# Storing the last base rows between the fourth and the fifth load of expert rows, and issuing two counting transfers before the last root

## The chip, the cores and the metric

The kernel runs on one core of one Trainium2 chip. The metric is the device time of one execution, in microseconds. The engines are named as in the profile: PE is TensorE, DVE is VectorE, ACT is ScalarE, POOL is GpSimd, SP is SyncE. SP and POOL also issue transfers (DMAs); a transfer that takes its row addresses from a list in memory is called indirect and is issued by POOL.

## The reference, cut to what matters

The input is 32 graphs of 512 nodes with 256 features, and an adjacency matrix for each. One layer is computed:

```python
x = x + gnn(layernorm(x), adj, ...)      # masked attention inside each graph, relu(att @ v @ Wo + bo)
x = x + ffn(layernorm(x), ...)           # 8 experts, 2 chosen per row
# ffn on the rows of all graphs (N = 16384, D = 256):
#   out = tokens
#   rw, re = top_k(softmax(tokens @ router_w.T), 2);  rw = rw / rw.sum()
#   for e in range(8):
#       h = gelu(tokens @ w1[e] + b1[e]);  y = h @ w2[e] + b2[e]
#       out = out + combine[:, e:e+1] * y
```

So each row of the result is a base (the attention's output plus its own normalised copy) plus two weighted expert rows. The kernel writes the base to the output in memory and afterwards adds the expert rows to it there.

## The kernel before, in words

There are two stages, and no scheduler: the order of each engine's instructions is the order of the code, and engines meet at semaphores.

**Attention and routing** (lines 303 to 1171) goes over the 32 graphs, software-pipelined, two graphs per turn of a loop. For each graph DVE computes the statistics of the second normalisation (`stats2`), POOL takes the root of the variance and scales the rows (`root("2", ...)` at lines 393 to 400 and `apply2` at lines 402 to 409), PE, ACT and DVE route the rows (`route_in`, `route_logits`, `route_choose`, `finish_routing`), and POOL scatters each row to its two places in a table of expert rows, `rows_dram`, with eight indirect DMAs for each graph (line 430). `base` (line 422, POOL) adds the normalised copy to the residual rows in `x1`, and SP stores the result to the output (line 333, for the last graph line 1242). Behind the last graph DVE makes a table of blocks from the counts: 135 blocks of 256 rows of one expert each.

The tail of this stage runs without overlap: `root("2", G - 1)`, `apply2`, `write_ids`, the 16 scatters of the last two graphs and `base(G - 1, 1)` on POOL stand one behind the other, and PE's `route_in(G - 1)` waits for `apply2` and for the counts of the graph before (`ranks_read`).

**Experts** (lines 1174 to 1473) goes over the 135 blocks. There are eight slots (`SLOTS`), used in turn. For each block:

- SP reads the block's first row from a table and loads 256 rows of 272 numbers into `xrow` (line 1236). For the first eight blocks (`FIRST_LOADS`) it also reads for how many scatters it has to wait, so that an early block needn't wait for the last graphs.
- PE transposes the rows (line 1424, 4 instructions), does the first matmul in three split products (`layer1`, 12 instructions) and the second with its bias (`layer2`, 14 instructions): 30 instructions a block. ACT and DVE split and activate between them.
- DVE weighs the result by the gate into `y` (line 1357, two instructions) and, a block ahead, picks the rows' numbers and gates out of `xrow` (lines 1366 and 1367). `pick` waits until the adds of the block that had this slot before are done (`free_again`).
- POOL adds the two halves of `y` to the rows of the output (line 1271, two indirect DMAs with an add). Adds of blocks that may hit the same row wait for each other by the semaphores `added`.

Before POOL's first add two things stand: a wait until all base rows have landed in the output (`base_stored`, line 1253), and a pair of small transfers of 512 bytes each into `first_count`, a buffer that nothing reads (line 1275), whose landing brings the two `added` semaphores to 16, from which all later counts start. On SP the store of the last graph's base rows stands behind the first eight loads.

Of the kernel before, what the change touches and what calls it, by code (L numbers as in the profile page):

```python
# [18 lines left out]
P = 128  # L19
F32 = mybir.dt.float32  # L20
# [13 lines left out]
def build_program(nc, x, adj, wv, bv, wk, bk, wq, bq, wo, bo, router_w, w1, b1, w2, b2, out):  # L34
# [25 lines left out]
    def tiles(rows, g):  # L60

        at = bass.ds(g * N, N) if not isinstance(g, int) else slice(g * N, (g + 1) * N)
        return rows[at, :].rearrange("(t p) d -> p t d", p=P)

    with ExitStack() as whole:
        def sb(stack, name, shape, dt):
            return stack.enter_context(nc.sbuf_tensor(name, shape, dt))

        def sem(name):
            return whole.enter_context(nc.semaphore(name))  # L70
# [6 lines left out]
        ident = sb(whole, "ident", [P, P], F32)  # L77
# [25 lines left out]
        def early(g, n=2):  # L103

            return isinstance(g, int) and g < n

        def wait_apart(eng, what, value):

            eng.wait_ge(what, value)  # L109
            eng.sem_inc(waited_apart, 1)  # L110


        with ExitStack() as ph:
# [140 lines left out]
            id_step = sem("id_step")  # L254

            scattered = [sem(f"scattered{q}") for q in range(2)]

            def rows_of(q, pair):

                return 16 * 2 * T * pair + (16 * (E + 7) if q == 1 else 0)  # L260
# [86 lines left out]
            def gpsimd_attention(pool):  # L347
# [45 lines left out]
                def root(n, g, read):  # L393

                    wait_apart(pool, var_ready[n], g + 1)
                    if not (isinstance(g, int) and g == 0):
                        pool.wait_ge(read, g)
                    pool.tensor_tensor(rstd[n][:], var_eps[n][:], minus_half[:], ALU.pow).then_inc(root_step[n], 1)
                    pool.wait_ge(root_step[n], g + 1)
                    pool.tensor_tensor(norm_bias[n][:], neg_mean[n][:], rstd[n][:], ALU.mult).then_inc(rstd_ready[n], 1)  # L400
# [17 lines left out]
                def base(g, q):  # L418

                    pool.wait_ge(x1_ready, 2 * g + 2)  # L420
                    pool.wait_ge(xn2_ready, g + 1)
                    pool.tensor_tensor(x1[:, q], x1[:, q], rows[:, q, :, 0:D], ALU.add).then_inc(base_ready, 1)

                def scatter(g, q, some=range(T)):
                    wait_apart(pool, id_ready, g + 1)
                    wait_apart(pool, gates_ready, g + 1)
                    wait_apart(pool, slots_ready, g + 1)
                    for t in some:
                        for k in range(2):
                            pool.indirect_dma_start(  # L430
                                rows_dram, bass.IndirectOffsetOnAxis(ap=slot[:, q, k, t:t + 1], axis=0),
                                rows[:, q, t, :], None).then_inc(scattered[q], 16)
# [9 lines left out]
                def graph(g, q, pair, first=False, last=False, load_after=True):  # L442

                    if not early(g):
                        scatter(g - 2, 1 - q, range(EARLY_TILES))
                    if not first:
                        root("2", g - 1, xn2_ready)
                        apply2(g - 1, q, pair)
                    if not early(g):
                        scatter(g - 2, 1 - q, range(EARLY_TILES, T))  # L450
                    if not first:
                        write_ids(g - 1, q, pair)
                        base(g - 1, q)
                    if load_after:
                        root("1", g + 2, xn_ready)
                    if not last:
                        wait_apart(pool, shift_ready, 4 * g + 4)
                        neg_of_mask(g + 1)
# [5 lines left out]
                    graph(2 * i + 1, 0, i)  # L464
                graph(G - 2, 1, G // 2 - 2, load_after=False)
                graph(G - 1, 0, G // 2 - 1, last=True, load_after=False)
                root("2", G - 1, xn2_ready)
                apply2(G - 1, 1, G // 2 - 1)
                write_ids(G - 1, 1, G // 2 - 1)
# [704 lines left out]
        with ExitStack() as ph:  # L1174

            SLOTS = 8
# [25 lines left out]
            h_lo_done = sem("h_lo_done")  # L1202
            ye_psum = sem("ye_psum")
            y_weighed = sem("y_weighed")
            added = [sem(f"added{q}") for q in range(2)]
            first_count = nc.dram_tensor("first_count", [2, P], F32, kind="Internal").ap()

            def expert(eng, j):

# [8 lines left out]
            def adds_done(blocks):  # L1218

                return 16 + ADDS * blocks  # L1220

            def sync_experts(sp):
                sp.wait_ge(table_ready, 2)
                sp.wait_ge(pad_ids_stored, 16)
                sp.wait_ge(id_step, G)

                def load_rows(j, s):
                    at = sp.value_load(first_row[0:1, bass.ds(j, 1)], min_val=0, max_val=DUMMY + (PAD_SETS - 1) * BLOCK)
                    if early(j, FIRST_LOADS):
                        for q in range(2):  # L1230
                            due = sp.value_load(landed[0:1, q, bass.ds(j, 1)], min_val=rows_of(q, MIDDLE // 2), max_val=rows_of(q, G // 2))
                            wait_apart(sp, scattered[q], due)
                    if not early(j, SLOTS):
                        wait_apart(sp, xT_psum, j - SLOTS + 1)
                        wait_apart(sp, picked, j - SLOTS + 1)
                    sp.dma_start(xrow[:, s].rearrange("p t r -> p (t r)"),
                                 rows_dram[bass.ds(at, BLOCK), :].rearrange("(p t) r -> p (t r)", t=TB)).then_inc(xrow_loaded[s], 16)

                for j in range(SLOTS):
                    load_rows(j, j)  # L1240
                sp.wait_ge(base_ready, G)
                sp.dma_start(tiles(out, G - 1), x1[:, 1]).then_inc(base_stored, 16)
                for q in range(2):
                    sp.wait_ge(scattered[q], rows_of(q, G // 2))
                with sp.Fori(1, LOOP) as i:
                    for s in range(SLOTS):
                        load_rows(SLOTS * i + s, s)
                for j in range(SLOTS * LOOP, NBLOCKS):
                    load_rows(j, j % SLOTS)

            def gpsimd_experts(pool):
                pool.wait_ge(table_ready, 4)
                pool.wait_ge(base_stored, 16 * G)
                def pairs_before(s, turn, other):

                    return SLOTS // 4 * turn + ((s // 2 + 1) // 2 if other else s // 4)

                def add_rows(j, s, turn):
                    mine = (s // 2) % 2
                    if not early(j, 1):  # L1260
                        now = pool.value_load(clash[0:1, bass.ds(j, 1)], min_val=0, max_val=ADDS)  # L1261
                        if s % 2 == 1:
                            wait_apart(pool, added[mine], now + adds_done(2 * pairs_before(s, turn, False)))
                        elif not early(j, 2):
                            wait_apart(pool, added[mine], adds_done(2 * pairs_before(s, turn, False)))
                        if not early(j, 2):
                            wait_apart(pool, added[1 - mine], now * 2 + adds_done(2 * pairs_before(s, turn, True) - 2))
                    wait_apart(pool, picked, j + 1)
                    wait_apart(pool, y_weighed, j + 1)
                    for t in range(TB):  # L1270
                        pool.indirect_dma_start(out, bass.IndirectOffsetOnAxis(ap=token[:, s, t:t + 1], axis=0),  # L1271
                                                y[:, s, t, :], None, compute_op=ALU.add).then_inc(added[mine], 16)

                for q in range(2):
                    pool.dma_start(first_count[q:q + 1, :], ident[q:q + 1, :]).then_inc(added[q], 16)
                for q in range(2):
                    pool.wait_ge(added[q], 16)
                for j in range(SLOTS):
                    add_rows(j, j, 0)
                with pool.Fori(1, LOOP) as i:  # L1280
                    for s in range(SLOTS):
                        add_rows(SLOTS * i + s, s, i)
                for j in range(SLOTS * LOOP, NBLOCKS):
                    add_rows(j, j % SLOTS, j // SLOTS)

                for q in range(2):
                    pool.wait_ge(added[q], adds_done(sum((j // 2) % 2 == q for j in range(NBLOCKS))))
# [236 lines left out]
```

## Time and profile before

| | us |
|---|---|
| median of 3 runs | 1537.94 (1537.7 to 1538.48) |
| the profiled execution | 1539.31 |
| its span | 1537.6 |
| PE busy in the span | 1439.2 (94%) |
| POOL busy in the span | 989.1 (64%) |
| DVE busy in the span | 1216.8 (79%) |
| POOL's adds, line 1271, 270 of them | 422.3 busy, 87.5 idle before them |

The profiled execution is 1.71 us longer than its span; all times in the rows are counted from the span's start. Busy shares over the whole span mix the two stages: the first lasts until about 1000 us, and the second is the rest. For a DMA that POOL issues, the busy time in a row is the time in which POOL writes it out, not the time until the data have landed.

### The profile page before, as it was taken

How to read it: one execution, taken by the hardware profiler on the slowest of the kernel's cores; microseconds unless marked ns; L12 is line 12 of the kernel's file. 1: busy time of each engine (PE TensorE's matmuls, PEld its weight loads, DVE VectorE, ACT ScalarE, POOL GpSimd, SP SyncE). 2: the span in 40 equal slices, each digit the busy share in tenths (PEclk: the TensorE clock that was granted, in tenths of full speed). 3: DMA queues.
4: the chain of work that ended last, by engine and by line, in shares of the span. 5: the costliest groups of instructions: out<-in, count | busy, mean ns of one | idle time of the engine just before them, and what ended most of it. 6: DMA issues, size and time to landing. Idle time of an engine off the chain costs nothing. (4 is left out here: it accounts for less than half of the span.)

```text
span 1537.6 us, 38265 instructions
## 1 busy us (share of the span) xinstructions
PE 1439.2 (94%) x9886; PEld 1284.5 (84%) x9887; DVE 1216.8 (79%) x3738; ACT 929.3 (60%) x1939; POOL 989.1 (64%) x951
## 2 busy tenths in 40 slices
PE   5999999999999999999999999499999999999992
PEld 4888888888888888888888888389999999999992
DVE  5789989988988898888888888767766767777661
ACT  4555565655656565555555655367777777777771
POOL 4254665566456546646655654748888888888886
PEclk9999999999999999999999999689999999999996
DMA  8434333433333343343334333278888888898875
GB/s 267 160 113 141 123 112 124 144 112 119 126 137 108 126 140 112 126 137 127 112 132 142 112 115 104 83 166 149 148 144 144 144 141 141 145 147 146 141 112 63
DMA packets 146291, 203.09 MB, mean 132 GB/s; under 512 B 14326, under 2 KB 103306, under 8 KB 146250
## 3 DMA queue, kind: packets, MB, share of 16 engines
q0 software_dynamic: 52560, 75.73, 28.4%
q1 hardware_dynamic: 93508, 126.77, 25.8%
q8 instruction: 15, 0.25, 0.1%
q14 instruction: 24, 0.20, 0.0%
q10 hardware_dynamic: 184, 0.15, 0.0%
HBM read 110.12 MB, written 92.48 MB: 132 GB/s over the span
## 5 line engine op out<-in xcount | busy, mean ns | idle before, releaser
L430 POOL DMA_INDIRECT rows_dram<-rows,slot x256 | 255.4, 998 | 355.7 <-DVE slot L735 277.4
L1271 POOL DMA_INDIRECT out_rows<-y,token x270 | 422.3, 1564 | 87.5 <-issue 44.0
L1408 PE MATMUL bank<-xT_hi,now 128*128 128x256 f32 x540 | 164.3, 304 | 0.0
L538 ACT ACTIVATE prob<-prob,neg_max 128x512 f32<-128x512 f32 x128 | 92.1, 720 | 102.4 <-DVE neg_max L790 102.4
L1408 PE MATMUL bank<-w_hi,h_hi 128*128 x540 | 153.0, 283 | 0.0
L1410 PE MATMUL bank<-xT_hi,now 128*128 128x256 f32 x540 | 152.9, 283 | 0.0
L1409 PE MATMUL bank<-xT_lo,now 128*128 128x256 f32 x540 | 152.5, 282 | 0.0
L1410 PE MATMUL bank<-w_hi,h_lo 128*128 x540 | 152.4, 282 | 0.0
L1409 PE MATMUL bank<-w_lo,h_hi 128*128 x540 | 152.4, 282 | 0.0
L491 ACT ACTIVATE xn<-x_norm,norm_bias,rstd 128x256 f32<-128x256 f32 x128 | 66.6, 591 | 117.4 <-POOL norm_bias L400 117.4
L1366 DVE COPY token<-xrow 128x2 uint32<-128x2 uint32 x135 | 31.7, 235 | 127.3 <-DMA out_rows<-y,token 123.9
L624 DVE TENSOR_TENSOR qk_lo<-bank,qk_hi 128x512 fp32r<-128x512 f32 x128 | 88.1, 688 | 54.9 <-ACT bank L509 54.7
L1312 ACT ACTIVATE h_hi<-bank,b_all 128x256 fp32r<-128x256 f32 x270 | 113.3, 471 | 26.9 <-PE bank L1410 16.9
L1296 ACT CAST xT_hi<-bank 128x512 fp32r<-128x512 f32 x135 | 79.2, 587 | 80.9 <-PE bank L1424 79.0
L1357 DVE TENSOR_SCALAR y<-bank,gate 128x256 f32<-128x256 f32 x270 | 117.0, 475 | 2.3 <-PE bank L1410 2.3
L508 ACT ACTIVATE qk_hi<-bank,bias_qk 128x512 fp32r<-128x512 f32 x128 | 89.3, 698 | 35.8 <-PE bank L998 31.6
L1312 ACT ACTIVATE bank<-bank,b_all 128x256 f32<-128x256 f32 x270 | 109.7, 452 | 0.0
L549 ACT CAST oT_hi<-bank 128x512 fp32r<-128x512 f32 x64 | 37.5, 586 | 116.8 <-PE bank L998 113.2
L1302 ACT CAST now<-w_hi 128x512 fp32r x135 | 83.8, 621 | 39.3 <-issue 25.0
L996 PE MATMUL bank<-qk_hi 128*128 128x512 f32 x256 | 103.6, 405 | 2.1 <-DVE qk_lo L624 2.1
L996 PE MATMUL bank<-w_hi,v_hi 128*128 128x512 f32 x256 | 103.6, 405 | 0.9 <-DVE w_hi L624 0.9
L1376 DVE TENSOR_TENSOR h_lo<-bank,h_hi 128x512 fp32r<-128x512 f32 x135 | 92.6, 686 | 14.7 <-ACT bank L1312 13.5
(217 smaller groups left out, 4949.2 us busy)
## 6 DMA issues: line engine op xcount, KB each, us to landing
xrow<-rows_dram SPq DMA_DIRECT2D x135, 272.0 KB, 3.4
adj_t<-in_adj SPq DMA_DIRECT2D x32, 1024.0 KB, 5.4
x_norm<-in_x SPq DMA_DIRECT2D x32, 512.0 KB, 3.5
x_res<-in_x SPq DMA_DIRECT2D x32, 512.0 KB, 4.0
out_rows<-x SPq DMA_DIRECT2D x32, 512.0 KB, 2.9
out_rows<-y,token POOLq DMA_INDIRECT x270
w_lo<-in_L_ffn_w SPq DMA_DIRECT2D x16, 256.0 KB, 6.4
rows_dram<-rows,slot POOLq DMA_INDIRECT x256, 2.5
```

What stands on the lines that cost most here:

```text
L430: pool.indirect_dma_start(rows_dram, bass.IndirectOffsetOnAxis(ap=slot[:, q, k, t:t + 1], axis=0), rows[:, q, t, :], None).then_inc(scatte ...
L508: act.activation(qk_hi[:, u, :], bank[4 + u][:], ACT.Relu, bias=bias).then_inc(qk_hi_ready, 1)
L538: act.activation(prob[:, t, :], prob[:, t, :], ACT.Exp, bias=neg_max[:, t:t + 1], scale=-1.0, accum_out=row_sum[:, t:t + 1]).then_inc(prob ...
L624: return dve.tensor_tensor(dst, src, hi.bitcast(F32), ALU.subtract)
L996: pe.matmul(dst, a_hi, b_hi, start=start, stop=False)
L1271: pool.indirect_dma_start(out, bass.IndirectOffsetOnAxis(ap=token[:, s, t:t + 1], axis=0), y[:, s, t, :], None, compute_op=ALU.add).then_i ...
L1312: i = act.activation(h_hi[:, s % HSLOTS, c, :] if half else full, full, ACT.Gelu, bias=b1_all[:, bass.ds(e, 1), c:c + 1].rearrange("p o c ...
L1357: i = dve.tensor_scalar(y[:, s, t, :], bank[4 + s % YBANKS][:, t * D:(t + 1) * D], gate[:, s, t:t + 1], None, ALU.mult)
L1376: dve.tensor_tensor(both(h_lo[:, s % HSLOTS]), bank[2 + s % 2][:], both(h_hi[:, s % HSLOTS]).bitcast(F32), ALU.subtract).then_inc(h_lo_don ...
L1408: pe.matmul(dst, a_hi, b_hi, start=start, stop=False)
L1409: pe.matmul(dst, a_hi, b_lo, start=False, stop=False)
L1410: return pe.matmul(dst, a_lo, b_hi, start=False, stop=stop)
```

## The change

SP stores the base rows of the last graph behind the fourth load of expert rows, so that loads 5 to 8 come after the store. POOL issues the two counting transfers into `first_count` behind its work on graph G - 1's attention and in front of `root("2", G - 1)`; before, they stood behind the wait for the base rows. The waits for the counts stay where they were. The semaphores and the buffer are declared earlier for that.

```diff
@@ gpsimd_attention
                 graph(G - 2, 1, G // 2 - 2, load_after=False)
                 graph(G - 1, 0, G // 2 - 1, last=True, load_after=False)
+                for q in range(2):
+                    pool.dma_start(first_count[q:q + 1, :], ident[q:q + 1, :]).then_inc(added[q], 16)
                 root("2", G - 1, xn2_ready)
                 apply2(G - 1, 1, G // 2 - 1)
                 write_ids(G - 1, 1, G // 2 - 1)
@@ sync_experts
-                for j in range(SLOTS):
+                for j in range(SLOTS // 2):
                     load_rows(j, j)
                 sp.wait_ge(base_ready, G)
                 sp.dma_start(tiles(out, G - 1), x1[:, 1]).then_inc(base_stored, 16)
+                for j in range(SLOTS // 2, SLOTS):
+                    load_rows(j, j)
                 for q in range(2):
                     sp.wait_ge(scattered[q], rows_of(q, G // 2))
@@ gpsimd_experts
                 for q in range(2):
-                    pool.dma_start(first_count[q:q + 1, :], ident[q:q + 1, :]).then_inc(added[q], 16)
-                for q in range(2):
                     pool.wait_ge(added[q], 16)
                 for j in range(SLOTS):
                     add_rows(j, j, 0)
```

The order on SP, before, at the end of the first eight loads; `TENSOR_LOAD` reads a number of a table into a register, `x` in the store is `x1`, and `ISA` is a register or semaphore instruction:

```order
L1228 TENSOR_LOAD first_row
L1228 ISA x2
L1231 TENSOR_LOAD landed
L1231 ISA x2
L1231 TENSOR_LOAD landed
L1231 ISA x2
L1236 ISA
L1236 DMA xrow<-rows_dram 128x544
L1242 DMA out_rows<-x 128x4x256
L1245 UNCONDITIONAL_BRANCH
```

This is the eighth load, the store, and the entry of the loop over the later loads. After, at the end of the fourth load (lines are two further down):

```order
L1233 TENSOR_LOAD landed
L1233 ISA x2
L1238 ISA
L1238 DMA xrow<-rows_dram 128x544
L1244 DMA out_rows<-x 128x4x256
L1230 TENSOR_LOAD first_row
L1230 ISA x2
```

The store has moved past four loads, each with three reads of a table.

The order on POOL, before, from the base rows of graph G - 2 to the first adds:

```order
L422 TENSOR_TENSOR x1<-x1,rows 128x1024
L398 TENSOR_TENSOR rstd2<-var_eps2,minus_half 128x4
L400 TENSOR_TENSOR norm_bias2<-neg_mean2,rstd2 128x4
L407 TENSOR_SCALAR rows<-x1,rstd2,norm_bias2 128x256 x4
L414 CAST rows<-id_f 128x4
L416 TENSOR_SCALAR id_f<-id_f 128x4
L430 DMA rows_dram<-rows,slot 134144x272 x16
L422 TENSOR_TENSOR x1<-x1,rows 128x1024
L1275 DMA first_count<-ident 16x1x8 x2
L1271 DMA out_rows<-y,token 17664x256 x2
```

The same piece after:

```order
L424 TENSOR_TENSOR x1<-x1,rows 128x1024
L470 DMA first_count<-ident 16x1x8 x2
L400 TENSOR_TENSOR rstd2<-var_eps2,minus_half 128x4
L402 TENSOR_TENSOR norm_bias2<-neg_mean2,rstd2 128x4
L409 TENSOR_SCALAR rows<-x1,rstd2,norm_bias2 128x256 x4
L416 CAST rows<-id_f 128x4
L418 TENSOR_SCALAR id_f<-id_f 128x4
L432 DMA rows_dram<-rows,slot 134144x272 x16
L424 TENSOR_TENSOR x1<-x1,rows 128x1024
L1275 DMA out_rows<-y,token 17664x256 x2
```

The pair of counting transfers has moved past the root, the scaling, 16 scatters and the last base rows, and nothing stands any more between the last base rows and the first add but waits.

## Rows read from the trace of the kernel before

**Rows 1.** Stretches: busy us (instructions) of PE, PEld, DVE, ACT, POOL; clock; DMA.
```profile
1000.00:1010.00 10.00, 6.96 (x37) 6.39 (x38) 3.29 (x8) 3.76 (x9) 5.24 (x4) 0.63 0.63 175
1030.00:1040.00 10.00, 10.00 (x87) 10.00 (x86) 7.72 (x21) 8.12 (x18) 8.17 (x7) 1.00 0.88 153
1100.00:1200.00 100.00, 97.34 (x807) 95.36 (x806) 69.62 (x186) 73.83 (x162) 83.83 (x54) 1.00 0.89 144
1500.00:1537.00 37.00, 8.55 (x61) 7.85 (x59) 6.67 (x19) 3.69 (x9) 26.25 (x17) 0.62 0.58 64
```

**Rows 2.** The adds' line: durations in ns, and who waited for it.
```profile
L1271 POOL DMA_INDIRECT out_rows<-y,token x270: 1546/1552/1891, 1024.6 to 1529.6; - x135
...
  DVE token L1366: 123.9, 61
```

**Rows 3.** POOL in time: start, us, instruction, idle before it.
```profile
1003.67 2.37 POOL L422 TENSOR_TENSOR x<-x,rows 128x1024 f32<-128x1024 f32 x1
1020.21 1.11 POOL L1275 DMA_DIRECT2D first_count<-ident  x2 [14.17 <-DMA out_rows<-x]
1024.58 1.89 POOL L1271 DMA_INDIRECT out_rows<-y,token  x1 [3.26 <-DVE y L1357]
...
1028.72 1.55 POOL L1271 DMA_INDIRECT out_rows<-y,token  x1 [0.30 <-DMA out_rows<-y,token]
...
1032.42 1.55 POOL L1271 DMA_INDIRECT out_rows<-y,token  x1 [0.30 <-issue]
...
1529.58 1.55 POOL L1271 DMA_INDIRECT out_rows<-y,token  x1 [0.30 <-issue]
```

**Rows 4.** SP's DMAs in time, then the store's landing and the loads' group.
```profile
1000.43 0.35 SPq L1236 DMA_DIRECT2D xrow<-rows_dram  x1
...
1005.30 0.33 SPq L1236 DMA_DIRECT2D xrow<-rows_dram  x1
...
1015.41 0.43 SPq L1242 DMA_DIRECT2D out_rows<-x  x1
...
DMA to landing us min/median/max: 4.2/4.2/4.2
...
xrow<-rows_dram SPq DMA_DIRECT2D x135, 272.0 KB, 3.4
```

**Rows 5.** DVE's weighing of blocks 0 to 2, and PE's transposes of block 4.
```profile
1012.06 0.87 DVE L1357 TENSOR_SCALAR y<-bank,gate 128x256 f32<-128x256 f32 x2
...
1015.97 0.87 DVE L1357 TENSOR_SCALAR y<-bank,gate 128x256 f32<-128x256 f32 x2
...
1020.09 0.87 DVE L1357 TENSOR_SCALAR y<-bank,gate 128x256 f32<-128x256 f32 x2
...
1018.67 0.60 PE L1424 MATMUL bank<-ident,xrow 128*128 128x128 f32 x4
```

**Rows 6.** POOL, DVE and PE in time around the last root and the scatters.
```profile
972.36 2.34 POOL L422 TENSOR_TENSOR x<-x,rows 128x1024 f32<-128x1024 f32 x1
974.98 1.04 POOL L398 TENSOR_TENSOR rstd<-var_eps,minus_half 128x4 f32<-128x4 f32 x1 [0.28 <-DVE var_eps L638]
976.53 2.17 POOL L407 TENSOR_SCALAR rows<-x,rstd,norm_bias 128x256 f32<-128x256 f32 x4 [0.24 <-POOL norm_bias L400]
980.56 1.31 POOL L430 DMA_INDIRECT rows_dram<-rows,slot  x1 [1.32 <-DVE slot L735]
...
996.85 3.02 POOL L430 DMA_INDIRECT rows_dram<-rows,slot  x1 [0.30 <-issue]
...
978.88 0.16 DVE L724 TENSOR_TENSOR carry<-carry,bank 128x8 f32<-128x8 f32 x1
979.56 0.17 DVE L735 CAST slot<-slot_f 128x8 uint32<-128x8 f32 x1
996.56 2.48 DVE L880 TENSOR_TENSOR w_lo<-w_lo,w_hi 128x512 fp32r<-128x512 f32 x4
...
979.10 1.97 PE L1020 MATMUL bank<-ident,rows 128*128 128x128 f32 x8 [1.38 <-DVE carry L724]
```

More of the change, by code:

```diff
@@ L256, in build_program @@
             scattered = [sem(f"scattered{q}") for q in range(2)]
+            added = [sem(f"added{q}") for q in range(2)]
+            first_count = nc.dram_tensor("first_count", [2, P], F32, kind="Internal").ap()
             def rows_of(q, pair):
@@ L1204, in build_program @@
             y_weighed = sem("y_weighed")
-            added = [sem(f"added{q}") for q in range(2)]
-            first_count = nc.dram_tensor("first_count", [2, P], F32, kind="Internal").ap()
             def expert(eng, j):
```

## The prediction, made before the changed kernel was run

> **What bounds the kernel now.** I read the busy times by stretch first, then the adds' own line, then POOL, SP and DVE in order of time around 1000 us.
>
> The expert stage looks bound by PE, which is busy 97% of it. It isn't. A block costs PE 30 instructions. Between 1030 and 1040 us PE issued 87, so a block took 10 / (87/30) = 3.45 us; between 1100 and 1200 us it issued 807, which is 3.72 us a block, at the same granted clock of 1.00 [rows 1]. Something slows PE by 0.27 us a block, and the adds' line names it: DVE's pick waited for adds 61 times, 123.9 us in all [rows 2]. POOL issues an add in 1.55 us and the next 0.30 us later, so two adds, one block, last 3.70 us (1028.72 to 1032.42) [rows 3]. From the first add at 1024.58 to the last at 1529.58 there are 269 steps in 505.00 us, 1.877 each: POOL works through without a gap that matters. PE is nearly done when POOL is not: of the last 37 us it is busy 8.55, POOL 26.25 [rows 1]. So the span is
>
> 1024.58 (first add) + 505.00 (269 steps) + 1.55 (last add) + 6.47 (landing and end) = 1537.60,
>
> and the run of the profile is 1.71 more, 1539.31. The median of the runs shown is 1537.94, 1.37 below the profiled one; what I take off the span I take off that median.
>
> So the end follows the start of the adds, as long as data for them are there. What holds the first add? POOL finishes the last base rows at 1003.67 + 2.37 = 1006.04, then waits 14.17 us for SP's store [rows 3]. SP issues it only at 1015.41, behind eight loads, and it lands 4.2 us later [rows 4], at 1019.6; 0.60 us after that POOL issues the counting pair (1020.21 to 1021.32), waits for its landing, and the first add starts at 1024.58 [rows 3]. The first block's data were weighed at 1012.06 + 0.87 = 1012.93 [rows 5]: 11.65 us unused.
>
> **The change part by part.**
>
> *The store.* The fourth load is issued at 1005.30 [rows 4], and the base rows are ready at 1006.04, so SP waits there about 0.4 us and issues the store at about 1006.1, 9.3 us earlier. With the landing of before it is in at 1010.3. Its price: loads 5 to 8 come later. The loads stand 2.4 us apart (1000.43 to 1005.30 are two steps), of which 0.35 is the DMA itself, so SP spends about 2 us on reading tables for each. Load 5 comes at 1006.1 + 0.43 + 2.0 + the delay worked out below, near 1009.3. With the loads' 3.4 us to landing it is there at 1012.7; PE asks for it at 1018.67 [rows 4, 5]. That gap of 6 us covers the cost, which I take as nothing; if the cover went, each late microsecond would be one on block 4's data, for which POOL has about 1.5 us to spare by then (below).
>
> *The counting pair.* Behind the base wait it goes, with its landing: POOL then needs only the wait's own delay. In the new place it stands between the base rows of graph G - 2, which end at 972.36 + 2.34 = 974.70, and the root, which began at 974.98, being held until then by DVE's variance [rows 6]. The pair took 1.11 us on POOL [rows 3]. With the 0.24 us of idle time that the row of the scaling shows between two such instructions it runs from 974.94 to 976.05, and the root begins then: 1.07 us late. Behind the root stand the scaling, which ended at 976.53 + 2.17 = 978.70, and PE's transposes, which began at 979.10 because they waited for DVE's count until 978.88 + 0.16 = 979.04 [rows 6]. That is 0.34 us of cover, so PE starts 1.07 - 0.34 = 0.73 us late. From there ACT, PE and DVE follow each other to the table of blocks and to the first load without a gap, so everything behind shifts by 0.73 us: the first load, the weighed blocks, the last scatters, the last base rows (1006.8) and the store (1006.9, landed 1011.1). The scatters in between cover nothing: the first waits for DVE's slots anyway. The lower end for this cost is 0, if the pair is taken up in the root's own idle time; the upper end stands with the rivals.
>
> *What is late next.* After the change the base rows are in at 1011.1, and the first weighed block comes at 1012.93 + 0.73 = 1013.66: POOL waits for data, not for the store. From a release by DVE to an indirect DMA took 0.83 us (slots done at 979.56 + 0.17 = 979.73, scatter at 980.56) [rows 6]. The lower bound is the 0.06 us from DVE's count to PE's transposes (979.04 to 979.10); I take 0.83, the same kind of instruction behind the same kind of wait. The first add then starts at 1014.49 instead of 1024.58.
>
> *Does POOL then starve?* From the first add, block 1 began 4.14 us later (1028.72) and block 2 7.84 us later (1032.42) [rows 3]. POOL would reach block 1 at 1018.63 and block 2 at 1022.33. Block 1 is there at 1015.97 + 0.87 + 0.73 + 0.83 = 1018.40. Block 2 is there at 1020.09 + 0.87 + 0.73 + 0.83 = 1022.52 [rows 5], 0.19 us too late: POOL waits that long. From then on PE gains 0.27 us a block on POOL, and block 4 has some 1.5 us to spare. So block 2 starts at 1022.52 instead of 1032.42, and all adds behind it shift by 9.90 us.
>
> **Sum:** 1537.6 - 9.9 = 1527.7 for the span, 1529.4 for a run like the profiled one, and 1537.94 - 9.9 = **1528.0** for the median. By parts it does not add up: the store alone would move the first add by 9.3 us (it would land at 1010.3, and the 4.97 us with the pair follow); the pair alone would move it by some 3.4 (store 0.73 later, landed at 1020.3, add 0.83 behind). Together they reach the data, which is 9.9.
>
> Own range: with a release of 0.06 us and no shift in front, block 2 starts at 1021.02, a gain of 11.4; with 1.1 us of shift in front and half a microsecond of starving it is about 9. So 1526.5 to 1529.
>
> **Rivals.**
>
> *The counting pair gets stuck.* DVE works on small tiles while the pair is written. One scatter, at 996.85, took 3.02 us, where the one at 980.56 took 1.31, while DVE worked through four subtractions (996.56 to 999.04) [rows 6]. If the pair took that long instead of 1.11, it would cost 1.91 us more, in front of everything: the gain falls to 8.0, the time is 1529.9. Against it: none of DVE's work there is such a subtraction on 512 columns. The Trainium skill's page "SBUF — State Buffer", section "SBUF: two separate sides", says that GpSimd can't write descriptors while a DVE copy holds the port pair that both share. By that rule the adds too should suffer under DVE's copies, and the scatter at 996.85 looks like it; the adds' median of 1552 ns, close to their minimum of 1546 [rows 2], shows that most don't.
>
> *The store lands late.* It now meets the loads and the last scatters; the DMA share between 1000 and 1010 us was 0.63 [rows 1]. If its landing doubles to 8.4 us it is in at 1015.3, the first add starts at 1016.1, block 2 at 1024.0: a gain of 8.5, 1529.5. Up to 6.7 us of landing costs nothing.
>
> *The change does nothing.* If PE set the end, the earlier adds would only wait for data later: 1537.9. For it speaks PE's 97%; against it PE's idle tail and DVE's 123.9 us.
>
> *Slower.* PE now runs ahead for longer, so loads and adds share the DMA engines at the full rate for most of the stage, not for its first 40 us. If that stretched adds to their longest (1891 ns against 1552 [rows 2]) the price is 0.339 us each; from 29 such adds the gain of 9.9 is gone, and with one in four (67) the time is 1528.0 + 22.9 = 1551. Against it: between 1028.72 and 1032.42 POOL kept its 1.85 us a step with PE at full rate, and the DMA share there, 0.88, is that of the slowed stretch, 0.89 [rows 1, 3].
>
> **Chances.** The forecast, gain of 9 to 11.4: 0.75. The stuck pair: 0.09. The late store: 0.07. Nothing: 0.04. Slower: 0.05. What a measurement can tell from no change is about 0.2%, 3.1 us. Faster is the sum of the first three, 0.91; same 0.04; slower 0.05. The range reaches over the two smaller gains: 1526.5 to 1530.6.
>
> **What would show it.** In the changed profile: SP's store at about 1006.9; the root at about 976.05 and PE's transposes behind it at 979.8; the first add near 1014.5, released by DVE's weighing and not by the store or the counts; block 2's first add near 1022.5; the last add near 1519.6, with the same 6.5 us behind it. DVE's wait for adds should shrink much, since PE's lead on POOL grows only by 0.27 us a block from nearly none. It is wrong if POOL idles before adds beyond block 3, if the adds' mean step leaves 1.87 to 1.89 us, or if the first add is released by the store.

## The result, and the profile after

The changed kernel took 1530.47 us (median of 5 runs, 1528.34 to 1531.08), the kernel before 1538.48 (5 runs, 1537.7 to 1539.07). The ratio is 0.9944, with a 95% interval of 0.9931 to 0.9956: 8.6 us less, between 6.8 and 10.6; the two medians differ by 8.0. The forecast was 9.9 us. Timed again later, beside the kernel before, the changed kernel gave 0.9942 (0.9928 to 0.9956).

In the profiled execution, whose span is 1529.4 us, the front of the expert stage came out near the forecast, and about two of the ten microseconds were lost behind it. First POOL of the changed kernel in order of time: start, us, instruction, idle before it and what ended it (line 424 is the last graphs' base rows, 470 the counting pair, 400 the root, 409 the scaling, 1275 the adds).

```profile
972.34 2.34 POOL L424 TENSOR_TENSOR x<-x,rows 128x1024 f32<-128x1024 f32 x1
974.63 1.13 POOL L470 DMA_DIRECT2D first_count<-ident  x2
975.77 1.05 POOL L400 TENSOR_TENSOR rstd<-var_eps,minus_half 128x4 f32<-128x4 f32 x1
...
1004.05 2.38 POOL L424 TENSOR_TENSOR x<-x,rows 128x1024 f32<-128x1024 f32 x1
1014.75 1.63 POOL L1275 DMA_INDIRECT out_rows<-y,token  x1 [8.32 <-DVE y L1359]
1016.68 1.56 POOL L1275 DMA_INDIRECT out_rows<-y,token  x1 [0.30 <-issue]
1018.55 1.55 POOL L1275 DMA_INDIRECT out_rows<-y,token  x1 [0.30 <-issue]
...
1022.29 1.55 POOL L1275 DMA_INDIRECT out_rows<-y,token  x1 [0.30 <-issue]
...
1521.37 1.55 POOL L1275 DMA_INDIRECT out_rows<-y,token  x1 [0.30 <-issue]
```

The first add starts at 1014.75 where it was 1024.58, and it is released by DVE's weighing, not by the store [rows 3]. Block 2 starts at 1022.29 instead of 1032.42, 10.13 us earlier. The last add starts at 1521.37 instead of 1529.58, only 8.21 us earlier. Behind it lie 1.55 us and a tail of 6.48, as before (6.47). So between block 2 and the last add the same 265 steps took 499.08 us and not 497.16: 1.92 us were given back there.

SP's store, PE's transposes behind the root and DVE's weighing of blocks 0 and 2 in the same profile, in order of time; they answer to [rows 4 to 6].

```profile
979.69 0.66 PE L1024 MATMUL bank<-ident,rows 128*128 128x128 f32 x2 [2.16 <-POOL rows L409]
998.50 0.36 SPq L1238 DMA_DIRECT2D xrow<-rows_dram  x1
1005.72 0.33 SPq L1238 DMA_DIRECT2D xrow<-rows_dram  x1
1006.46 0.40 SPq L1244 DMA_DIRECT2D out_rows<-x  x1
...
1013.06 0.87 DVE L1359 TENSOR_SCALAR y<-bank,gate 128x256 f32<-128x256 f32 x2
...
1020.10 0.87 DVE L1359 TENSOR_SCALAR y<-bank,gate 128x256 f32<-128x256 f32 x2
```

The store's own line gives 3.5 us to landing, so it is in at 1009.96, almost 5 us before the first add starts. PE's transposes now wait for POOL's scaling (line 409) and not for DVE's count.

Two of the stretches of [rows 1], of the changed kernel: us, busy time (instructions) of PE, PEld, DVE, ACT and POOL, granted clock, DMA share, GB/s.

```profile
1030.00:1040.00 10.00, 10.00 (x88) 10.00 (x86) 8.13 (x21) 7.71 (x18) 8.48 (x6) 1.00 0.94 154
1100.00:1200.00 100.00, 100.00 (x854) 100.00 (x853) 78.85 (x200) 77.88 (x171) 83.84 (x54) 1.00 0.90 148
```

The adds' line of the changed kernel (shortest, median and longest in ns), and who waited for it; then its group on the page (busy us, mean ns, idle us before):

```profile
L1275 POOL DMA_INDIRECT out_rows<-y,token x270: 1549/1553/1820, 1014.8 to 1521.4; - x135
...
  DVE token L1368: 82.7, 45
```

```profile
L1275 POOL DMA_INDIRECT out_rows<-y,token x270 | 424.4, 1572 | 92.1 <-issue 45.7
```

PE now runs unhindered far longer: 854 instructions between 1100 and 1200 us, where it had been 807. DVE's waits for adds fell from 123.9 to 82.7 us. Yet POOL's adds last 424.4 us instead of the 422.3 of the table above, a mean of 1572 ns where 422.3 / 270 is 1564, with a median that did not move. So a few adds got longer. Counted in POOL's order of time, 22 of before's 270 adds lasted over 1.57 us, and 36 of the changed kernel's; what they took above 1.55 us adds up to 3.55 and 5.42 us. Of that, 0.43 and 0.11 us lie ahead of block 2. Behind it, up to the start of the last add, the adds took 416.52 us where they had taken 414.14, and the pauses between them 82.56 where they had been 83.01: 2.38 more and 0.45 less are the 1.92 us.

### The profile page after: what moved, and what is told of

It is laid out like the page before. It is cut to its first block and busy times, and to the rows that moved or that the text cites. A ratio compares the mean times of both kernels' runs of the same rounds, so it can differ in the third digit from the quotient of the medians.

```text
span 1529.4 us, 38265 instructions
## 1 busy us (share of the span) xinstructions
PE 1433.9 (94%) x9886; PEld 1283.1 (84%) x9887; DVE 1224.5 (80%) x3738; ACT 929.6 (61%) x1939; POOL 991.8 (65%) x951
## 5 line engine op out<-in xcount | busy, mean ns | idle before, releaser
L1275 POOL DMA_INDIRECT out_rows<-y,token x270 | 424.4, 1572 | 92.1 <-issue 45.7
L1368 DVE COPY token<-xrow 128x2 uint32<-128x2 uint32 x135 | 31.1, 230 | 95.4 <-DMA out_rows<-y,token 82.7
```

## The experiments

Where do the long adds come from? Laid beside DVE's order of time, every long add of both profiles overlaps one kind of instruction, DVE's copy of the low half of an expert's first matrix (line 1350 before, 1352 after; 512 columns, 0.43 us, once a block), and only in two places: the copy starts between 0.31 us before the add and the add's start (14 of 22, and 23 of 36), or 1.07 to 1.22 us behind it (8, and 13). (The add with 0.31 is POOL's first, which took 1.63 us or more in every profile, whatever stood beside it.) Two long adds of the changed kernel and DVE's copies there, then an add that has a copy in its middle and isn't longer, then an add beside which it is the copy that is longer:

```profile
1039.12 1.82 POOL L1275 DMA_INDIRECT out_rows<-y,token  x1 [0.30 <-issue]
1039.10 0.42 DVE L1352 CAST now<-w_lo 128x512 fp32r x1
...
1052.39 1.66 POOL L1275 DMA_INDIRECT out_rows<-y,token  x1 [0.30 <-DMA out_rows<-y,token]
1053.55 0.42 DVE L1352 CAST now<-w_lo 128x512 fp32r x1
...
1031.70 1.55 POOL L1275 DMA_INDIRECT out_rows<-y,token  x1 [0.30 <-DVE y L1359]
1032.09 0.42 DVE L1352 CAST now<-w_lo 128x512 fp32r x1
...
1225.25 1.55 POOL L1275 DMA_INDIRECT out_rows<-y,token  x1 [0.30 <-issue]
1225.85 0.68 DVE L1352 CAST now<-w_lo 128x512 fp32r x1
```

My theory: POOL's adds set the end, so the time follows the start of the first add and the sum of the adds' lengths; the lengths vary with where copies happen to fall. The rivals: transfers crowd while PE runs ahead; the counting pair is what held the first add; the store's landing still sets it.

### Which part of the change did it

The store alone (the changed kernel with the pair put back):

```diff
-                for q in range(2):
-                    pool.dma_start(first_count[q:q + 1, :], ident[q:q + 1, :]).then_inc(added[q], 16)
                 root("2", G - 1, xn2_ready)
...
+                for q in range(2):
+                    pool.dma_start(first_count[q:q + 1, :], ident[q:q + 1, :]).then_inc(added[q], 16)
                 for q in range(2):
                     pool.wait_ge(added[q], 16)
```

> The store alone is moved; the counting pair stays behind the base wait. Theory (POOL's adds set the end, so the time follows the start of the first add): no shift in front, store at about 1006.1, landed 1009.6 to 1010.3, then 4.97 us with the pair and its landing, first add at 1014.6 to 1015.3, 9.3 to 10 us earlier than before; less 0 to 2 us for adds that are longer than before's. 1528 to 1531, the same as the whole change within a microsecond. Rival (the whole change needed both parts, since the pair's landing held the first add): a gain of about 4, 1534.

Measured: 1529.58 us where the kernel before took 1540.54 on that chip, ratio 0.9933 (0.992 to 0.9947). The first add came at 1013.66, a microsecond earlier than forecast for this case.

The pair alone (the changed kernel with the store put back):

```diff
-                for j in range(SLOTS // 2):
+                for j in range(SLOTS):
                     load_rows(j, j)
                 sp.wait_ge(base_ready, G)
                 sp.dma_start(tiles(out, G - 1), x1[:, 1]).then_inc(base_stored, 16)
-                for j in range(SLOTS // 2, SLOTS):
-                    load_rows(j, j)
```

> The counting pair alone is moved; the store stays behind the eighth load. Theory: the store comes 0.4 us later than before (1015.8), lands at 1020.0, the first add follows by 0.8 at 1020.8 instead of 1024.58: a gain of 3.8, 1534 to 1535. Rival (the pair does not matter, the store does): no gain, 1538.

Measured: 1537.27 against 1540.54, ratio 0.9981 (0.9972 to 0.999), 2.9 us where 3.8 had been forecast. The first add came at 1021.03.

The pair far in front, with the store moved as in the change:

```diff
                 store_padding()
+                for q in range(2):
+                    pool.dma_start(first_count[q:q + 1, :], ident[q:q + 1, :]).then_inc(added[q], 16)
...
-                for q in range(2):
-                    pool.dma_start(first_count[q:q + 1, :], ident[q:q + 1, :]).then_inc(added[q], 16)
                 root("2", G - 1, xn2_ready)
```

> The whole change, but the counting pair is issued behind the padding stores near 39 us, where POOL idles, and not in front of the last root. Theory: the shift of 0.4 to 0.6 us in front goes, weighed data and first add come at about 1014.3 instead of 1014.75; 0.4 us less than the changed kernel, 1530.0. Rival (the pair's place costs nothing, or the prediction's 0.73): 0 or 0.7 less.

Measured: 1530.68, ratio 0.994 (0.9926 to 0.9953). The first add came at 1013.66; the time can't be told from that of the changed kernel.

The store behind the sixth load:

```diff
-                for j in range(SLOTS // 2):
+                for j in range(6):
                     load_rows(j, j)
...
-                for j in range(SLOTS // 2, SLOTS):
+                for j in range(6, SLOTS):
                     load_rows(j, j)
```

> The changed kernel with the store behind the sixth load of expert rows instead of the fourth. Theory (the first add waits for weighed data, and the store has about 4 us to spare): store at 1010.8 instead of 1006.46, landed at 1014.3 to 1015.0, first add at 1015.1 to 1015.8, so 4.3 us of delay cost only 0.4 to 1.1 us: 1530.9 to 1531.6. Rival (the store's landing still sets the first add): 4.3 us more, 1534.8.

Measured: 1531.18, ratio 0.9941 (0.9927 to 0.9954), not the 1534.8 of a store that still sets the first add; from the changed kernel's ratio it can't be told. SP, DVE and POOL of this kernel in order of time:

```profile
1011.58 0.44 SPq L1244 DMA_DIRECT2D out_rows<-x  x1
...
1013.76 0.87 DVE L1359 TENSOR_SCALAR y<-bank,gate 128x256 f32<-128x256 f32 x2
1016.58 1.63 POOL L1275 DMA_INDIRECT out_rows<-y,token  x1 [9.36 <-DVE gate L1369]
```

Its line gives the store 4.1 us, so it lands at 1015.68; block 0 is weighed at 1014.63: now the store is the later one, and the add follows it by 0.90 (the row names DVE's pick as the releaser; a wait for several is put down to one of them). Attention ended later in this execution: the base rows of graph G - 2 began at 973.09 and not at 972.34. Less these 0.75 us, and one profile against one, the store came 4.37 us later than in the changed kernel and the first add 1.08. So some 3.3 us of a later issue cost nothing, and the rest came through: the place behind the fourth load has that to spare, the one behind the sixth is a microsecond too late.

Since attention's end moves from one execution to the next by a microsecond either way, the front is compared from the start of graph G - 2's base rows (line 422 or 424, at 972.36 before). All times in us behind it, one profile each:

| kernel | root | PE's transposes | first load | first add |
|---|---|---|---|---|
| before | 2.62 | 6.74 | 25.71 | 52.22 |
| before, again | 2.61 | 6.74 | 25.72 | 52.04 |
| the pair alone | 3.45 | 7.38 | 26.21 | 48.59 |
| the store alone | 2.62 | 6.75 | 25.50 | 41.46 |
| store, and pair near 39 us | 2.61 | 6.74 | 25.72 | 41.71 |
| the change | 3.43 | 7.35 | 26.16 | 42.41 |
| the change, again | 3.43 | 7.35 | 26.17 | 41.87 |

With the pair in front of the root, the root comes 0.82 us later, PE's transposes 0.61, the first load 0.45: the shift is there, each time, and shrinks on its way. Once the store is moved, it buys nothing: the store alone starts the adds at least as early. Why, its profile shows (POOL; line 1277 is the pair, 1273 the adds):

```profile
1009.58 1.11 POOL L1277 DMA_DIRECT2D first_count<-ident  x2 [3.93 <-DMA out_rows<-x]
1013.66 1.66 POOL L1273 DMA_INDIRECT out_rows<-y,token  x1 [2.97 <-DVE y L1359]
...
1011.91 0.87 DVE L1359 TENSOR_SCALAR y<-bank,gate 128x256 f32<-128x256 f32 x2
```

The base rows landed after 3.3 us and not 4.2, the pair is issued at 1009.58, and 4.08 us later the first add starts. Block 0 was weighed at 1011.91 + 0.87 = 1012.78, and 0.83 us behind that is 1013.61: the counts and the data come in at the same time.

### Where the two microseconds went

The copy replaced, in the changed kernel, by a multiply that also writes a sum:

```diff
-                    dve.tensor_copy(now1[:, s % 2, 1], w12_lo[:, bass.ds(e, 1), 0, :].bitcast(F32).rearrange("p o n -> p (o n)")).then_inc(now1_lo, 1)
+                    dve.tensor_scalar(now1[:, s % 2, 1], w12_lo[:, bass.ds(e, 1), 0, :].bitcast(F32).rearrange("p o n -> p (o n)"), 1.0, 0.0,
+                                      ALU.mult, ALU.add, accum_out=copy_sum[:, s % 2:s % 2 + 1]).then_inc(now1_lo, 1)
```

> The changed kernel; DVE's copy of the low half of the first expert matrix (one a block, from on-chip memory to on-chip memory, 512 columns, 0.43 us) becomes a multiply by 1 that also writes a sum, which should run at half the copy's speed, about 0.6 us. Theory (of the 9.9 us, 1.9 were given back because 36 adds instead of 22 were longer than 1.57 us, each where that copy started close to its start or 1.1 to 1.2 us behind it: the two hold each other up): no add or hardly one over 1.57 us, from block 2 to the last add about 494 us instead of 499.1; 5 us less than the changed kernel, ratio to before about 0.991. Rival (adds are longer because transfers crowd while PE runs ahead): 30 or more long adds as before, 499 us, ratio 0.994.

Measured: 1524.88 against 1539.45 on that chip, ratio 0.9907 (0.9892 to 0.9923). A stretch of this kernel, its adds' line, and DVE's new instruction with the reading of its sum:

```profile
1100.00:1200.00 100.00, 100.00 (x851) 100.00 (x851) 85.33 (x229) 78.03 (x172) 83.75 (x54) 1.00 0.90 149
```

```profile
L1276 POOL DMA_INDIRECT out_rows<-y,token x270: 1549/1553/1630, 1014.5 to 1516.2; - x135
```

```profile
1031.84 0.68 DVE L1353 TENSOR_SCALAR_CACHE_REDUCE now<-w_lo 128x512 fp32r x1
1032.44 0.09 DVE L1353 DVE_READ_ACCUMULATOR now<-w_lo 128x1 f32 x1
```

PE runs ahead as much (851 instructions) and the DMA share is the same 0.90, and still only one add is left above 1.57 us, POOL's first. Nor is it that the new instruction misses the two places: leaving the first add out, 35 adds have it start 0.02 to 0.23 us before them or 1.07 to 1.22 us behind their start, and none is long; of the changed kernel's adds, 38 have the copy there, and 35 are long. So crowding isn't the cause. DVE's instruction takes 0.68 us for 0.43, and the kernel is faster for it.

The same replacement in the kernel before:

> The kernel before with the same replacement of the copy. Theory: the 22 long adds (3.55 us) go, from block 2 to the last add 494 us instead of 497.2; 3.5 us less, ratio 0.9977; against the changed kernel with the replacement the full 10 us of the earlier start show. Rival (crowding): 22 long adds, no gain.

Measured: 1535.83, ratio 0.9978 (0.9969 to 0.9987), two long adds. The two kernels without the copy stand 10.95 us apart (1535.83 and 1524.88, same chip; by the intervals of the ratios each of the two is uncertain by 1.4 to 2.4 us).

The copy twice:

```diff
-                    dve.tensor_copy(now1[:, s % 2, 1], w12_lo[:, bass.ds(e, 1), 0, :].bitcast(F32).rearrange("p o n -> p (o n)")).then_inc(now1_lo, 1)
+                    dve.tensor_copy(now1[:, s % 2, 1], w12_lo[:, bass.ds(e, 1), 0, :].bitcast(F32).rearrange("p o n -> p (o n)"))
+                    dve.tensor_copy(copy_again[:, s % 2], w12_lo[:, bass.ds(e, 1), 0, :].bitcast(F32).rearrange("p o n -> p (o n)")).then_inc(now1_lo, 1)
```

> The changed kernel with the copy done twice, the second time into a buffer that nothing reads. Theory (copies and adds hold each other up): about twice as many long adds, 60 to 75, and 5 us more than the changed kernel, from block 2 to the last add 503 to 505 us, ratio to before about 0.997. Rival (crowding, or chance of the execution): 30 to 40 long adds, 499 us, ratio 0.994.

Measured: 1537.05, ratio 0.9983 (0.9974 to 0.9992); the adds' line reads:

```profile
L1276 POOL DMA_INDIRECT out_rows<-y,token x270: 1549/1554/1959, 1014.1 to 1527.5; - x135
```

84 adds were long, by 12.3 us together; nearly the whole gain of the change is gone through one more copy a block, though the first add started at 1014.13. Twice as many copies more than doubled the long adds, and went beyond the 60 to 75 that were forecast.

The kernel before once more, and the changed kernel once more:

> The kernel before once more, for a second profile. Theory that the number of long adds hangs on how copies and adds happen to fall in an execution: not 22 but somewhere between 20 and 40, and the time from block 2 to the last add moves with it (497.2 at 3.55 us of excess, 499.1 at 5.4). Rival (before has fewer since DVE waits for adds from 1060 us on, in step with them): 20 to 24 again. Ratio 1.0 in both.

> The changed kernel again, for a second profile beside the others. Theory (the front is fixed, the number of long adds is chance): block 2 at 1022.3 again within half a microsecond, between 20 and 45 long adds, ratio to before between 0.993 and 0.9956 as far as both kernels have about as many. Rival (the changed kernel has more long adds than before by its making): 36 or more again, and a ratio nearer to 0.995.

Measured: before again 1540.05, ratio 1.0004 (0.9995 to 1.0013); the changed kernel again 1530.37, ratio 0.9942 (0.9928 to 0.9956). Its block 2 came at 1020.57 and not within half a microsecond of 1022.3: attention ended 1.25 us earlier in that execution, and the first add came 0.54 us sooner behind it. The table below has the long adds of the profiles so far (over 1.57 us; their excess over 1.55 us), and the time from block 2's first add to the last add:

| kernel | long adds | excess, us | block 2 to last, us |
|---|---|---|---|
| before | 22 | 3.55 | 497.16 |
| before, again | 40 | 5.92 | 499.32 |
| the change | 36 | 5.42 | 499.08 |
| the change, again | 30 | 4.38 | 498.15 |
| the store alone | 30 | 4.61 | 498.21 |
| the pair alone | 36 | 5.14 | 499.10 |
| store, and pair near 39 us | 33 | 5.02 | 499.19 |
| store behind the sixth load | 33 | 4.31 | 497.95 |
| the change, copy replaced | 1 | 0.08 | 494.20 |
| before, copy replaced | 2 | 0.13 | 494.26 |
| the change, copy twice | 84 | 12.30 | 505.79 |

The time follows the excess down the whole table, to within a microsecond. In the eight profiles with one copy a block, every long add behind POOL's first two has a copy that starts 0.02 to 0.27 us before it (152 adds) or 1.07 to 1.26 us behind its start (97). And the kernel before, with nothing changed, had 22 long adds in one execution and 40 in another: the one from which I predicted was a lucky one in its adds, though not as a whole (it took 1539.31 us, above its kernel's median). That the change itself brings more long adds isn't seen: the seven other profiles with one copy a block have 30 to 40, and the most are those of before's second.

### Which version is best

All with the copy replaced, on one chip: the pair near 39 us, the pair back behind the base wait, and both parts as in the change.

> Store behind the fourth load, counting pair issued near 39 us, and the copy replaced as in the fifth run. Theory (the pair in front of the last root delays everything behind it, and with it the first add, by 0.4 to 1.1 us; without long adds that is no longer hidden): first add at about 1013.7 instead of 1014.5, 494.2 us from block 2 to the last add, 0.8 us less than the fifth run, ratio to before 0.990. Rival (the pair's place costs nothing): equal to the fifth run, 0.9907.

> Store behind the fourth load, counting pair back behind the base wait, and the copy replaced. Theory (the store alone does the whole work: the pair's landing, about 4.1 us behind the base rows, comes as late as the first weighed data, and the front isn't delayed): first add at 1013.7, as with the pair at the start, ratio 0.990. Rival (both parts are needed): first add 1 us later than with the pair at the start, 0.9907 or more.

> The fifth run again, beside the two others on one chip: both parts as in the change, copy replaced. First add at 1014.5, 494.2 us from block 2 to the last add, ratio 0.9907 in both theories; it is what the other two are compared with.

Measured, against 1539.46 for the kernel before: 1525.40, ratio 0.9909 (0.9895 to 0.9923); 1524.17, 0.9899 (0.9883 to 0.9914); 1525.04, 0.9904 (0.9888 to 0.992). First adds, counted as in the table of the front, at 41.84, 41.47 and 41.72; long adds, 1, 2 and 1. In front of the root the pair delays the first load again, 26.18 us against 25.74 and 25.73, but the first adds don't follow it: from the first load to block 0's weighing it took 14.40 us with the pair near 39 us and 13.85 with both parts as in the change. So the 0.8 us that the pair's place was forecast to gain is not shown. All three beat both kernels, and none can be told from the others. Leaving the pair where it was is the simplest.

## Why the prediction was right or wrong

*What bounds the kernel:* right. The end followed the start of the adds: the store alone, the pair alone and both moved the first add by different amounts (10.8, 3.6 and 9.8 to 10.4 us in the table of the front), and the time with it (10.3, 2.9 and 8.6 to 8.9 by the ratios).

*The store:* right in its effect, 1006.46 for the 1006.9 forecast; its landing took 3.5 us instead of 4.2. That it costs the later loads nothing held; POOL met no wait for data in the first blocks.

*The counting pair's shift:* too large. It began at once behind the base rows, not 0.24 us later, so the root came 0.82 us late and not 1.07; PE's 0.61 became 0.45 at the first load, where 0.73 had been carried through unchanged.

*The release of the first add:* right. From block 0's weighing (1013.06 + 0.87 = 1013.93) to the add are 0.82 us; 0.83 had been taken from a scatter. The add came at 1014.75 instead of 1014.49, in spite of the smaller shift, since PE took longer to block 0: from the first load to its weighing 14.56 us, where before it had been 13.99. In this profile TensorE's granted clock was still at its lower level, 1.2 GHz, until 1010 us, where before it had risen from 1007 on. Two stretches of the changed kernel (the clock is third from the end):

```profile
1006.00:1008.00 2.00, 2.00 (x12) 2.00 (x10) 0.57 (x1) 0.08 (x1) 0.43 (x1) 0.50 0.63 164
1008.00:1010.00 2.00, 2.00 (x11) 2.00 (x11) 0.51 (x1) 2.00 (x6) 0.00 (x0) 0.50 0.70 247
```

The same stretches of the kernel before:

```profile
1006.00:1008.00 2.00, 2.00 (x13) 2.00 (x13) 0.07 (x1) 0.58 (x2) 0.04 (x1) 0.63 0.54 139
1008.00:1010.00 2.00, 1.47 (x12) 1.27 (x12) 1.01 (x4) 2.00 (x6) 0.00 (x0) 1.00 0.53 139
```

That the late rise cost those 0.57 us is not tested by a run of its own, but the fourteen profiles agree with it: where the clock rose 8.9 us behind the first load, the weighing came 13.85 us behind it, and where it rose 11.5 us behind, 14.47 to 14.56. The forecast had no term for this. That its first add was off by only 0.26 us is in part luck: the shift that it had 0.28 too large took back half of the 0.57.

*Starving:* the forecast 0.19 us did not come. Block 2's data were there at 1020.97 + 0.83 = 1021.80, and POOL reached it at 1022.29. POOL's very first add took 1.63 us and not 1.89 (beside that one of before a copy had started).

*The sum:* at block 2 it was 10.13 for 9.90. The step that missed is the term behind it: 505.00 us for 269 steps of the adds were taken over as fixed. They had 3.55 us of excess in them that no rule of the kernel fixes, and 5.42 in the changed kernel's profile; the term measured 506.62. The mean step, 1.883 us, stayed inside the 1.87 to 1.89 that was named. So the median of 1530.47 us lies outside the prediction's own range, 1526.5 to 1529, and inside the one that was widened for the stuck pair and the late store by 0.13 us; neither of these came, so that it lies there is luck.

*Non-additive parts:* that the gains of the parts don't add up held (9.3, 3.4 and 9.9 forecast; 10.3, 2.9 and 8.6 by the ratios), but that both together do more than the store alone is not borne out. By the first adds in the table of the front they do 0.4 to 1 us less, and 0.25 with the copy replaced (41.72 and 41.47); the times can't tell the two apart.

*The rivals:* The stuck pair did not come, 1.13 us for 1.11. The late store did not either. The slower case had the right symptom, adds stretching, in 14 more adds where 29 of the longest would have been needed, and the wrong cause: not traffic, but DVE's copies. These I had considered under the stuck pair, and read the row too coarsely: that the adds' median stood at their minimum showed only that most adds meet no copy. The scatter at 996.85 was no case of a copy at all. Beside it stand subtractions, and it is as long in all fourteen profiles (2.95 to 3.02 us, where the ones next to it took 0.96), so copies are probably not the only DVE instructions that hold GpSimd up; no run here tests that.

The Trainium skill, page "SBUF — State Buffer", section "Who interferes with whom", says that a DVE copy in its fast mode and GpSimd exclude each other from a pair of ports, and that the form of the tensor_scalar instruction that also writes out its accumulator doesn't take the pair. The trace agrees: 36 long adds with copies, 84 with twice the copies, one with the accumulating form. The same section of the Trainium skill says that whoever issues first gets the pair for its whole instruction, and that the other is blocked as long. Here the measurement decides, and an add does not hold the pair from its start to its end: of the changed kernel's adds, 47 had a copy start 0.1 to 0.9 us behind their start, and none of these was long. In 18 of them it was the copy that was longer: those that started 0.53 to 0.82 us behind took 0.46 to 0.75 us and ended 1.28 to 1.29 us behind the add's start. In the other 29 neither was longer. The longest excess of an add in this kernel was 0.27 us, beside a copy of 0.42.

*Open:* whether the true gain is 9.9 or nearer to 8.6. The ratios' intervals hold both, and the excess of the long adds alone differs by more than that between two executions of one kernel (3.55 and 5.92 us). The 1.92 us given back are a difference of two single profiles: measured against before's second profile, 499.32 us from block 2 to the last add, the changed kernel gave nothing back (499.08 and 498.15). So they account for these two profiles, not for the medians; the spans of the two profiles of each kernel lie anywhere from 8.2 to 12.3 us apart.

## What to carry to other kernels

When the last stage is a chain of equal steps on one engine, what counts is when its first step starts; look there for a transfer that stands in a queue behind others not needed yet, and move that first. A term worked out as "so many steps of such a length" has a spread between executions: look at the longest steps in it, what lies beside them, and whether they would fall the same way again. Where GpSimd writes out indirect transfers at its limit, a slower form of a DVE copy, which leaves GpSimd alone, can be the faster one: here it gave about 5 us in the changed kernel and 3.4 in the kernel before, for one edit.

## What the runs showed of the hardware

An indirect add on GpSimd (1.55 us) is sensitive to a DVE copy between on-chip buffers (0.43 us) only in two places: a copy that starts 0.02 to 0.27 us before the add, or 1.07 to 1.26 us behind its start, cost it 0.03 to 0.27 us. In between, the add lost nothing, and a copy that started about half a microsecond behind the add's start or later, up to 0.85 us, was held itself: single copies took up to 0.78. A scatter beside DVE's subtractions took 2.95 to 3.02 us in every profile, where its neighbours took 0.96; that the subtractions are the cause is not tested. The rise of TensorE's clock in front of the expert stage came between 1007.2 and 1010.8 us in these profiles with nearly the same instructions before it, and from the first load to block 0's weighing it took 13.85 to 14.56 us over all profiles, longer where the clock rose later behind the first load: a first add forecast from one profile carries that spread.
